# An MLP layer over eight graphs: from a prologue and a loop of four-graph bodies to one unrolled block, with the norm in two pieces

## The diff under test

The prologue block and the loop become one block in which all eight graphs are unrolled, with constant DRAM addresses and one semaphore per input buffer. The last graph prepares none. The norm of the next graph's eight tiles, which ran as one piece behind the fourth row sum of the first half, is made of two pieces of four tiles, behind the second and the third row sum. The order on the other engines stays as it was.

```diff
-        def iteration(graphs, b_next, attend):
...
-            prepared = [*graphs[1:], b_next] if attend else [b_next]
-            computed = range(SPAN if attend else 0)
...
-                    def norm(h):
                         dve.wait_ge(s_deviation, h + 1)
...
-                        for i in range(TILES):
-                            center_and_scale(nc, normed[:, i, :], x_sb[:, parity(h), i, :],
-                                             moments[:, i, :]).then_inc(s_normed, 1)
...
-                            if n == 0:
-                                take_moments(g)
-                            for j in range(ROWS):
-                                i = (g * HALVES + n) * ROWS + j
-                                row = x_sb[:, g % 2, n * ROWS + j, :]
...
-                                nc.vector.tensor_tensor(row, projected[i % 3][:], row, ALU.add).then_inc(s_sum, 1)
-                            if n == 0:
-                                norm(g)
...
-        iteration(None, 0, False)
-        with nc.Fori(0, BATCH // SPAN) as span:
-
-            iteration([span * SPAN + g for g in range(SPAN)], (span * SPAN + SPAN) % BATCH, True)
-            m.clear()
...
+        s_x = [m.sem(f"x{i}") for i in range(2)]
...
+            def _(sp):
+                for h in range(BATCH):
+                    if h >= 2:
+                        sp.wait_ge(s_out, 16 * TILES * (h - 1))
+                    sp.dma_start(x_sb[:, h % 2], view(x_dram, h)).then_inc(s_x[h % 2], 16)
+                    if h:
                         for i in range(TILES):
+                            sp.wait_ge(s_sum, (h - 1) * TILES + i + 1)
+                            sp.dma_start(view(out_dram, h - 1)[:, i, :], x_sb[:, (h - 1) % 2, i, :]
+                                         ).then_inc(s_out, 16)
+                for i in range(TILES):
+                    sp.wait_ge(s_sum, (BATCH - 1) * TILES + i + 1)
+                    sp.dma_start(view(out_dram, BATCH - 1)[:, i, :], x_sb[:, (BATCH - 1) % 2, i, :]
+                                 ).then_inc(s_out, 16)
+                sp.wait_ge(s_out, 16 * TILES * BATCH)
...
+                for g in range(BATCH):
+                    for n in range(HALVES):
+                        cols = slice(n * BANK, (n + 1) * BANK)
+                        if n == 0:
+
+                            pe.wait_ge(s_turned_low, TURNS * (g + 1))
...
+                        for j in range(ROWS):
+                            if n == HALVES - 1 and g + 1 < BATCH:
+                                turn(g + 1, j)
...
+                def norm(h, tiles):
+                    if 0 in tiles:
                         dve.wait_ge(s_deviation, h + 1)
                         if h:
                             dve.wait_ge(s_turned, TURNS * h)
+                    for i in tiles:
+                        center_and_scale(nc, normed[:, i, :], x_sb[:, h % 2, i, :],
+                                         moments[:, i, :]).then_inc(s_normed, 1)
...
+                take_moments(0)
+                norm(0, range(TILES))
+                for k in range(TURNS):
+                    turned_to_low(0, k)
+                for g in range(BATCH):
+                    for n in range(HALVES):
...
+                        ahead = n == 0 and g + 1 < BATCH
+                        if ahead:
+                            take_moments(g + 1)
+                        for j in range(ROWS):
+                            i = (g * HALVES + n) * ROWS + j
+                            row = x_sb[:, g % 2, n * ROWS + j, :]
+                            if n == HALVES - 1 and g + 1 < BATCH:
+                                turned_to_low(g + 1, j)
+                            dve.wait_ge(s_projected, i + 1)
+                            dve.wait_ge(s_residual, g * TILES + n * ROWS + j + 1)
+                            nc.vector.tensor_tensor(row, projected[i % 3][:], row, ALU.add).then_inc(s_sum, 1)
+                            if ahead and j in (1, 2):
+                                norm(g + 1, range(TILES)[4 * (j - 1):4 * j])
```

More of the change, by code:

```diff
@@ L48 @@
 EPS = 1e-5
-SPAN = 4
 STATS = 6
@@ L1028, in mlp_layer @@
         fill(nc, exponent[:], -0.5, tag + "_exponent")
-        s_x, s_stats, s_normed, s_moments = m.sem("x"), m.sem("stats"), m.sem("normed"), m.sem("moments")
+        s_x = [m.sem(f"x{i}") for i in range(2)]
+        s_stats, s_normed, s_moments = m.sem("stats"), m.sem("normed"), m.sem("moments")
         s_shifted, s_deviation = m.sem("shifted"), m.sem("deviation")
@@ L1036, in mlp_layer @@
         ROWS = BANK // P
-        def iteration(graphs, b_next, attend):
-            prepared = [*graphs[1:], b_next] if attend else [b_next]
-            computed = range(SPAN if attend else 0)
[L1044 to L1060, removed]
-                            for i in range(TILES):
[L1062 to L1072, removed]
-                        for i in range(TILES):
[L1075 to L1083, removed]
-                        if i >= 2:
[L1086 to L1092, removed]
-                        for k in range(TURNS):
[L1094 to L1110, removed]
-                            for j in range(ROWS):
-                                if n == HALVES - 1:
-                                    turn(g, j)
-                                i = (g * HALVES + n) * ROWS + j
[L1115 to L1161, removed]
-                    def norm(h):
@@ new lines, in view, with _, turn, turned_view @@
+        def view(dram, b):
+            return dram[b].rearrange("(t p) d -> p t d", p=P)
+        with nc.Block() as block:
+            @block.sync
+            def _(sp):
[4 more added lines that the diff above has]
+                    if h:
+                        for i in range(TILES):
+                            sp.wait_ge(s_sum, (h - 1) * TILES + i + 1)
[6 more added lines that the diff above has]
+                sp.wait_ge(s_out, 16 * TILES * BATCH)
+            @block.gpsimd
+            def _(pool):
+                for h in range(BATCH):
+                    pool.wait_ge(s_moments, TILES * (h + 1))
+                    inverse_deviation(nc, pool, moments[:, :, 1], exponent[:], s_shifted, h, s_deviation)
+                    for i in range(TILES):
+                        row = x_sb[:, h % 2, i, :]
+                        pool.wait_ge(s_normed, h * TILES + i + 1)
+                        nc.gpsimd.tensor_tensor(row, row, bias_2[:], ALU.add).then_inc(s_residual, 1)
+            @block.tensor
+            def _(pe):
+                def turn(h, k):
+                    d, n, i = k % DIM_TILES, k // DIM_TILES, h * TURNS + k
+                    pe.wait_ge(s_normed, h * TILES + 4 * n + 4)
+                    if i >= 2:
+                        pe.wait_ge(s_turned_low, i - 1)
+                    for j in range(4):
+                        op = nc.tensor.transpose(turned[i % 2][:, j * P:(j + 1) * P],
+                                                 normed[:, 4 * n + j, d * P:(d + 1) * P], ident[:])
+                    op.then_inc(s_turned, 1)
+                for k in range(TURNS):
+                    turn(0, k)
+                for g in range(BATCH):
[3 more added lines that the diff above has]
+                            pe.wait_ge(s_turned_low, TURNS * (g + 1))
+                        for f in range(hid_tiles):
+                            i = (g * HALVES + n) * hid_tiles + f
+                            if i >= 3:
+                                pe.wait_ge(s_gelu, i - 2)
+                            for k in range(DIM_TILES):
+                                op = split_matmul(nc, hidden[i % 3][:], w1_high[:, k, f * P:(f + 1) * P],
+                                                  w1_low[:, k, f * P:(f + 1) * P], xt_high[:, g % 2, k, cols],
+                                                  xt_low[:, g % 2, k, cols], k == 0, k == DIM_TILES - 1)
+                            op.then_inc(s_hidden, 1)
+                        for j in range(ROWS):
+                            if n == HALVES - 1 and g + 1 < BATCH:
+                                turn(g + 1, j)
+                            i = (g * HALVES + n) * ROWS + j
+                            if i >= 3:
+                                pe.wait_ge(s_sum, i - 2)
+                            for f in range(hid_tiles):
+                                if j == 0:
+                                    pe.wait_ge(s_low, (g * HALVES + n) * hid_tiles + f + 1)
+                                op = split_matmul(nc, projected[i % 3][:], act_high[:, f, j * P:(j + 1) * P],
+                                                  act_low[:, f, j * P:(j + 1) * P], w2_high[:, f, :],
+                                                  w2_low[:, f, :], f == 0, f == hid_tiles - 1)
+                            op.then_inc(s_projected, 1)
+            def turned_view(xt, h, k):
+                d, n = k % DIM_TILES, k // DIM_TILES
+                return xt[:, h % 2, d, n * BANK:(n + 1) * BANK]
```

(91 more changed lines are left out.)

## The computation

```python
n2 = _ln(x1, ln2_g, ln2_b)
mlp = jax.nn.gelu(n2 @ w1 + b1, approximate=False) @ w2 + b2   # w1: 256 x 1024, w2: 1024 x 256
return x1 + mlp
```

## Where the time went without the edit

| | |
|---|---|
| median of 3 runs | 4161.85 us (4157.12 to 4164.53) |
| profiled execution | 4161.74 us, span 4159.9 us, granted TensorE clock 0.975 |
| TensorE matmuls busy | 3869.6 us (93%), 39024 instructions |
| VectorE / ScalarE / GpSimd busy | 3103.1 (75%) / 2741.0 (66%) / 1528.9 us (37%) |
| stretch 1378 to 1810 us (the MLP's graphs and the next layer's weights): TensorE, VectorE, ScalarE, GpSimd busy | 383.46, 271.93, 110.75, 65.11 of 432 us |
| first and last matmul of the MLP's graphs start | 1378.10 and 1773.12 us |

### Its profile

How to read it: one execution, slowest core, us unless ns; L and a number is a source line. 1 busy time by engine, 2 the same in 40 slices (tenths; PEclk the granted TensorE clock), 3 DMA queues, 4 the chain that set the end, 5 groups by cost and what they waited for, 6 DMA issues and landing times. The chain is left out here.

```text
span 4159.9 us, 100826 instructions
## 1 busy us (share of the span) xinstructions
PE 3869.6 (93%) x39024; PEld 3363.6 (81%) x39024; DVE 3103.1 (75%) x6318; ACT 2741.0 (66%) x5174; POOL 1528.9 (37%) x1251
## 2 busy tenths in 40 slices
PE   4999999999996798969999999997799999999997
PEld 3788888888885687859899898986688888888886
DVE  3887888888885676636666666665588888888887
ACT  3999999999995222223333333332689989998997
POOL 3334234234320211136666666663232132133121
PEclk9999999999998899989999999998899999999998
DMA  4323323423321111133333333332433233333330
GB/s 116 86 70 100 98 70 100 103 70 96 94 57 45 46 41 42 42 101 98 92 103 97 93 97 93 98 92 71 118 96 99 77 102 102 81 101 94 85 81 27
DMA packets 193548, 351.18 MB, mean 84 GB/s; under 512 B 29872, under 2 KB 135088, under 8 KB 193072
## 3 DMA queue, kind: packets, MB, share of 16 engines
q1 hardware_dynamic: 193072, 344.71, 30.2%
HBM read 202.00 MB, written 41.94 MB: 59 GB/s over the span
## 5 line engine op out<-in xcount | busy, mean ns | idle before, releaser
L782 DVE CUSTOM_DVE_ANT_0 l_probs<-l_scores,l_penalty 128x1024 f32<-128x1024 f32 x1024 | 1238.6, 1218 | 73.6 <-PE l_turned L637 39.3
L928 ACT ACTIVATE l_probs<-l_probs,l_row_min 128x1024 f32<-128x1024 f32 x1024 | 1189.1, 1161 | 72.4 <-DVE l_row_min L782 68.0
L637 PE MATMUL l_turned<-l_ident,l_probs 128*128 128x128 f32 x8192 | 1085.8, 275 | 23.0 <-ACT l_probs_t L753 19.5
L637 PEld LDWEIGHTS l_turned<-l_ident,l_probs 128*128 128x128 f32 x8192 | 919.4, 141 | 195.7 <-issue 122.5
L753 ACT COPY l_probs_t<-l_turned 128x512 f32<-128x512 f32 x1536 | 850.2, 591 | 53.7 <-PE l_turned L637 53.0
L616 PE MATMUL l_scores<-l_k_stack,l_q_stack 96*128 96x512 f32 x2048 | 700.3, 429 | 50.0 <-DVE l_row_min L782 28.1
L1415 POOL TENSOR_SCALAR l_penalty<-l_adj 128x1024 f32<-128x1024 int32 x128 | 467.4, 3651 | 291.1 <-DVE l_row_min L1584 283.1
L656 PE MATMUL l_summed<-l_probs_t,l_values 128*32 128x128 f32 x16384 | 500.3, 274 | 1.5 <-ACT l_probs_t L753 1.5
L753 DVE COPY l_probs_t<-l_turned 128x512 f32<-128x512 f32 x512 | 352.2, 688 | 186.9 <-PE l_turned L637 183.4
L1545 ACT ACTIVATE l_probs<-l_probs,l_row_min 128x1024 f32<-128x1024 f32 x128 | 147.4, 1152 | 495.6 <-DVE l_row_min L1584 495.6
L656 PEld LDWEIGHTS l_summed<-l_probs_t,l_values 128*32 128x32 f32 x16384 | 431.6, 110 | 44.4 <-issue 42.4
(11 more groups left out here) (207 smaller groups left out, 7828.2 us busy)
## 6 DMA issues: line engine op xcount, KB each, us to landing
l_penalty<-adj SPq DMA_DIRECT2D x128, 512.0 KB, 3.6
l_adj<-adj SPq DMA_DIRECT2D x128, 512.0 KB, 3.8
l_k_stack<-l_part_high SPq DMA_DIRECT2D x256, 128.0 KB, 2.4
l_q_stack<-l_part_high SPq DMA_DIRECT2D x256, 128.0 KB, 2.4
l_k_stack<-l_part_low SPq DMA_DIRECT2D x128, 128.0 KB, 2.4
l_q_stack<-l_part_low SPq DMA_DIRECT2D x128, 128.0 KB, 2.4
l_x_in<-after SPq DMA_DIRECT2D x16, 1024.0 KB, 7.1
after<-l_result SPq DMA_DIRECT2D x128, 128.0 KB, 3.7
```

What stands on the lines that cost most here:

```text
L637: op = nc.tensor.transpose(turned[half % 2][:, j * P:(j + 1) * P], probs[:, item % RING, k * P:(k + 1) * P], ident[:])
L782: nc.vector.tensor_tensor_reduce(out=probs[:, item % RING, :], in0=scores[item % 2][:], in1=penalty[:, tile, :], scale=1.0, scalar=3.0e38, ...
L928: nc.scalar.activation(probs[:, item % RING, :], probs[:, item % RING, :], ACT.Exp, bias=row_min[:, head:head + 1], scale=-1.0, accum_out= ...
```

## Forecast, written ahead of the run

The prediction took TensorE's back-to-back matmuls to set the MLP's time. Its terms, 12.7 + 11.2 + 1.7 + 1.6 = 27.2 us, took 4161.85 to 4134.6 us; predicted 4135 us, range 4125 to 4148.

## On the chip

New time over old: 0.9932, so faster.

The kernel takes 4131.91 us (median of 4 runs, 4131.52 to 4136.39) against 4161.61 us before (4 runs, 4157.12 to 4164.53): 29.7 us less, a ratio of 0.9932 with a 95% interval of 0.9915 to 0.9949. The profiled execution took 4131.52 us.

The account below looks back on a forecast made before the run.

Parts of the forecast that it names:

- The wait inside each graph: Hidden matmuls waiting for a gelu once per graph: an earlier norm removes 1.6 us per graph, all 12.7 us.
- The turn of the loop: Middle boundary between the two loop passes: costs 11.2 us, slow-clock matmuls behind it included, and goes with the loop.
- The way into the graphs: Boundary into the loop, 3.25 us before the first hidden matmul: some 1.7 us go, a last split stays.
- The last graph's unused preparation: Transposes for a graph nobody uses, 4 of 36 groups: at most 2.6 us, partly overlapped, say 1.6 us saved.
- the strongest way to the other side: TensorE without pauses granted less clock: at 0.9 of full speed, 41 us more, about 4175 us; slower had chance 0.02.

## Review

### Why the prediction was right, and where its terms were off

**The main cause.** The kernel is 29.7 us faster, because TensorE, which sets the MLP's time, lost its pauses: the one in each graph and the one at the turn of the loop. The norm's earlier place is worth 14.8 us by itself (4147.82 us with only the norm split, against 4162.64 beside it), and the single unrolled block, whose last graph prepares nothing, 17.0 us by itself (4145.67 us with the norm left late). The two overlap in the last graph's wait of 1.87 us, which either removes. The profile shows the idle time before the hidden matmuls going from 24.4 to 1.4 us, and the period of a graph from 47.63 to 45.76 us.

**The wait inside each graph: right in mechanism, too small in size.** The prediction said that the splits of the second half's gelus queue behind a norm of 5.23 us, that an earlier norm frees VectorE 2.2 us sooner, and that 1.6 us per graph go, 12.7 in all. With only the norm put late again the wait came back, 11.1 us for seven graphs. VectorE turned to the splits 2.67 us sooner (23.34 instead of 26.01 us behind the graph's first gelu). But each graph gained 1.87 us, 15.0 for eight. The mis-sized term is the idle time taken for the whole loss: matmuls of 0.39 us follow each other 0.229 us apart, so a pause of 1.59 us also loses the overlap of two neighbours, 0.16 us, and the first one behind it took 0.50 us instead of 0.39. 1.59 + 0.16 + 0.11 is 1.86 us. The starts alone say the same: across the pause two matmuls start 1.99 us apart (1457.13 and 1459.12), and the next follows after 0.34 us.

**Two pieces are not needed.** The prediction worked with two pieces and did not say whether their number matters. With the eight tiles normed in one run of 5.20 us behind the second row sum the kernel took 4132.81 us. The gain is from starting when the inverse deviations are there, in a pause of VectorE before the third row sum.

**The turn of the loop: right in size, 11.2 us forecast and 11.3 found.** What it is made of came out otherwise than expected before the run. With the two passes written one behind the other, stores drained, semaphores cleared and barrier kept, the kernel took 4158.11 us against 4162.64, the pause of TensorE fell from 8.46 to 4.10 us, and the boundary's cost from 11.2 to 5.9 us. So about half belongs to the drain, the clearing and the barriers with the slow clock behind them, and half to the jump back. The jump is long on TensorE alone: in the trace of before its compare-and-branch at the loop's turn lasts 3.98 us, against 0.05 to 0.07 us on the other four engines and 0.08 us on TensorE where the loop is left. The Trainium skill, "Advanced Engine Details and Errata", section Control Flow Timing, gives about 51 ns for an unconditional branch and 108 ns for one with a compare. The branches that wait for nothing took 50 to 80 ns here, so the measurement decides, and TensorE's 3.98 us are far more than either. A packet of 16 KB moves on the instruction queue within that branch and lands 1.4 us before its end, in both kernels with the loop, and none moves in the pause without it. That TensorE waits there for the instructions behind the jump fits all of this, but the trace does not say for which engine the packet is, and no run changed the length of the loop's body, so it is a reading of the traces and not shown by an experiment.

**The way into the graphs: 1.7 us forecast, 1.99 found** for the first hidden matmul, which now starts 0.05 us behind the end of its last input's split (1376.06). Another 0.44 us came in the first graph, where the matmuls ran at the slow clock (0.63 us each) for some 4.9 us instead of 5.7.

**The last graph's unused preparation: 1.6 us forecast, 1.91 found**, and 0.28 us at the loop's exit that the sum left out.

**The clock: the strongest way to the other side did not come.** It was that TensorE without pauses is granted less clock, and the time grows to 4175 us. In the 356 us without a pause the granted clock was 1.00. The forecast's terms make 27.2 us and the trace gives 30.8; 2.3 of the 3.6 between are the wait inside the graphs. The medians differ by 29.7.

### What to carry to other kernels

When an engine that is off the critical path has a long piece of work for the next item, start it when its last input is there and let short sums wait behind it, if the buffers allow that; look for the pause in that engine's timeline, since moving the piece counts and cutting it need not. Price a pause of TensorE at its idle time and the lost overlap, 1.87 for 1.59 us here, and, where it is a pause of several us, at the slow clock behind it as well. The turn of a hardware loop around a long block cost 11.2 us here, of which half came back by writing its passes out and the rest only by joining the blocks.

### What the runs showed of the hardware that was not expected

- The jump back of the loop costs TensorE some 3.5 us more than the queue that issues the loads: its first matmul came at 1580.04 us, the load's issue at 1576.49 and ScalarE's table load at 1576.15. Its branch lasted 3.98 us, theirs 0.05 us. With the passes written out, load and matmul came within 0.04 us. At the first entry into the loop, where nothing jumps back, TensorE (1378.10 us) and ScalarE (1378.00) started together as well.
- Behind a pause of 4.10 us the first three matmuls ran at or near the full rate (0.47, 0.39, 0.39 us). Then they fell to 0.63 us, the lower of the two levels, with a granted clock of 0.50 from 1575.24 to 1578.30 us. Behind the 8.46 us pause they were at 0.80 and 0.63 us at once; the granted clock was at 0.50 from 1575.50 us on, within the pause. So the clock's price of a pause is paid partly after work has begun again.
- VectorE is slower beside GpSimd. In the kernel before, the first rounding of a gelu took 0.96 us and the subtraction behind it 1.10 us while GpSimd added the bias to the normed graph's rows, and 0.42 and 0.69 us without it:

```profile
1451.52 6.21 POOL L1077 TENSOR_TENSOR mlp_x<-mlp_x,mlp_bias 128x256 f32<-128x256 f32 x8 [3.52 <-DVE mlp_normed L236]
...
1456.19 0.96 DVE L1192 CAST mlp_act_high<-mlp_act_full 128x512 fp32r<-128x512 f32 x1
1457.18 1.10 DVE L1194 TENSOR_TENSOR mlp_act_low<-mlp_act_full,mlp_act_high 128x512 fp32r<-128x512 f32 x1
```

  The Trainium skill, "SBUF — State Buffer", section "SBUF: two separate sides", says that the two engines share one pair of ports as an exclusive lock, for which a VectorE operation contends when it has two SBUF inputs (against a GpSimd operation that reads SBUF) or runs in a two-port mode. The subtraction has two such inputs; by that rule, the trace agrees. No run shows in which mode the rounding ran. An earlier norm moves GpSimd's adds forward too: in the change they ran from 1444.28 to 1450.49 us, the first rounding fell to 0.62 us, and the subtraction, which began at 1449.92, stayed at 1.11 us. With the norm in one early run the adds were over by 1451.70 us, and the subtraction, which began at 1452.02, took 0.69 us.
